# A two-layer graph attention kernel: the dense tiles of the graph two back move to the start of a turn, and the head values become one job

### What is the reference?

```python
# first layer, per graph: x is 512x128, adj 512x512 of 0 and 1, 4 heads of 32
row_zero = jnp.all(adj_mat == 0, axis=-1, keepdims=True)
adj = jnp.where(row_zero, jnp.float32(1e-06), adj_mat)
support = (inputs @ weight).reshape(b, n, H, D).transpose(0, 2, 1, 3)
logits = f1 + f2                       # f1, f2: support times weight_u, weight_v
w = jnp.where(logits >= 0, logits, NEG_SLOPE * logits)
masked = jnp.einsum('bhik,bkj->bhij', w, adj)
mask = masked != 0
attn = jax.nn.softmax(jnp.where(mask, masked, -jnp.inf), axis=3)
attn = jnp.where(mask, attn, 0.0)
out = jnp.einsum('bhij,bhjd->bhid', attn, support)
return jnp.tanh(out + bias + inputs @ proj_w.T + proj_b)     # heads side by side in out
# second layer: v, q, k are relu(x W^T + b), 512x128 each
scores = jnp.einsum('bih,bjh->bij', q, k)
h = jnp.clip(scores * mask, 0.0, CLAMP_HI) - NEG_PENALTY * (1.0 - mask)
out = jnp.einsum('bij,bjh->bih', jax.nn.softmax(h, axis=2), v)
# around them
x = _layernorm(x + layer0(x, adj)); x = _layernorm(x + layer1(x, adj))
```

### Which lines change?

The dense tiles of a turn stand in slots 0 to 3 and belong to the graph two back; the head tiles follow in slots 4 to 19. probT has five groups of four blocks, not two. The head values of all four heads are one job in slot 3 of the next turn: 16 matmuls over 512 columns each, where there were 64 over 128 columns. The transposes of the heads go into the bank of headsT in slot 5. Tanh, residual sum, centring, x1t, q, k, v and output scaling get slots of their own, in slots 7 to 19 of the turn, and there is one more turn at the end, which has dense tiles alone. The row sums of the next graph's adjacency are taken in slots 0 to 3, not 2 to 5. cap is in bf16 with two buffers and is made earlier in the turn; x_sb, v_sb and uv_row have one buffer.

```diff
-VALUES = {3: -1, 7: 3, 11: 7, 16: 11}
-UNITS = {0: 0, 4: 1, 8: 2, 16: 3}
-DENSE = 12
+DENSE = 0
+UNITS = {4: 0, 8: 1, 12: 2, 16: 3}
+VALUES = 3
+HEADS = 5
-LOGITS = {0: ((2, 0), (2, 1)), 1: ((2, 2), (2, 3)), 6: ((3, 0), (3, 1)), 7: ((3, 2),), 8: ((3, 3),),
-          9: ((H, 0),), 10: ((H, 1),), 11: ((H, 2),), 13: ((H, 3),),
-          15: ((H + 1, 0),), 16: ((H + 1, 1),), 17: ((H + 1, 2),), 18: ((H + 1, 3),)}
-ROUND = {0: (1, 0), 1: (1, 1), 4: (2, 0), 5: (2, 1), 10: (3, 0), 11: (3, 1), 16: (H, 0), 17: (H, 1)}
-EARLY_ROUND = {12: (H, 0), 13: (H, 1)}
-ROWSUMS = {2: (0,), 3: (1,), 4: (2,), 5: (3,)}
-ROW_SCALE = 7
-STATS2 = {17: ("o0", (0,)), 18: ("o1", (1,)), 19: ("o3", (2, 3))}
-WRITE_OUT = 8
+LOGITS = {4: (2, 0), 5: (2, 1), 6: (2, 2), 7: (2, 3), 8: (3, 0), 9: (3, 1), 10: (3, 2), 11: (3, 3),
+          12: (H, 0), 13: (H, 1), 14: (H, 2), 15: (H, 3),
+          16: (H + 1, 0), 17: (H + 1, 1), 18: (H + 1, 2), 19: (H + 1, 3)}
+ROUND = {0: (1, 0), 1: (1, 1), 8: (2, 0), 9: (2, 1), 12: (3, 0), 13: (3, 1), 16: (H, 0), 17: (H, 1)}
+ROWSUMS = {0: 0, 1: 1, 2: 2, 3: 3}
+ROW_SCALE = 9
+TANH = 7
+RESIDUAL = 10
+CENTRE = 14
+STATS2 = {5: ("o0", (0,)), 6: ("o1", (1,)), 7: ("o3", (2, 3))}
+WRITE_OUT = 15
-NEXT_JOBS = {3: "f2", 5: "f1", 7: "sp0", 8: "sp1"}
-PREV_JOBS = {4: "heads", 9: "x1t", 10: "q", 11: "k", 12: "v", 16: "o0", 17: "o1", 18: "o2", 19: "o3"}
+NEXT_JOBS = {3: "f2", 8: "f1", 9: "sp0", 10: "sp1"}
+DENSE_JOBS = {4: "o0", 5: "o1", 6: "o2", 7: "o3"}
+PREV_JOBS = {16: "x1t", 17: "q", 18: "k", 19: "v"}
 ...
-            def head_values(t, s):
-                h, p = (3, 1 - t.p) if s < 0 else (UNITS[s - s % NB], t.p)
-                pe.wait_ge(s_probT, t.tile(s) + 1)
-                if h == 0 and due(t.g):
-                    pe.wait_ge(s_headsT, t.g)
+            def head_values(t):
+                o = 1 - t.p
+                pe.wait_ge(s_probT, t.tile(-1) + 1)
+                if due(t.g - 1):
+                    pe.wait_ge(s_att, t.g - 1)
                 for b in range(NB):
-                    for i in range(NB):
-                        mm = nc.tensor.matmul(headsT[i * D:(i + 1) * D, h, :], support[p][:, b, h * D:(h + 1) * D],
-                                              probT[t.group(s)][:, i, b * P:(b + 1) * P],
-                                              start=(b == 0), stop=(b == NB - 1), tile_position=(0, i * D))
+                    for h in range(H):
+                        mm = nc.tensor.matmul(headsT[h * D:(h + 1) * D, :], support[o][:, b, h * D:(h + 1) * D],
+                                              probT[h][:, :, b * P:(b + 1) * P],
+                                              start=(b == 0), stop=(b == NB - 1), tile_position=(0, h * D))
                 mm.then_inc(s_value, 1)
 ...
             for t in turns():
                 for s in range(SLOTS):
-                    if s == DENSE:
-                        for r in t.due_now(s, LAG_T):
-                            flip_tile(t, r)
                     if t.has_tile(s):
-                        if DENSE <= s < DENSE + NB:
+                        if s < NB:
                             dense_scores(t, s, s - DENSE)
                         else:
                             head_scores(t, s, UNITS[s - s % NB], s % NB)
-                    if s in t.job and t.job[s] not in AFTER_FLIPS:
-                        side_job(t, s)
-                    if s != DENSE:
-                        for r in t.due_now(s, LAG_T):
-                            flip_tile(t, r)
-                    if t.job.get(s) in AFTER_FLIPS:
-                        side_job(t, s)
-                    if s in VALUES and t.has_tile(VALUES[s]):
-                        head_values(t, VALUES[s])
+                    for r in t.due_now(s, LAG_T):
+                        flip_tile(t, r)
+                    if s in t.job:
+                        side_job(t, t.job[s])
+                    if s == VALUES and t.prev:
+                        head_values(t)
+                    if s == HEADS and t.prev:
+                        heads_job(t)
```

More of the change, by code:

```diff
@@ L90 @@
-class Turn:
[L93 to L119, removed]
+NEXT_JOBS = {3: "f2", 8: "f1", 9: "sp0", 10: "sp1"}
@@ new lines, with __init__ @@
+DENSE_JOBS = {4: "o0", 5: "o1", 6: "o2", 7: "o3"}
+PREV_JOBS = {16: "x1t", 17: "q", 18: "k", 19: "v"}
+FIRST_JOBS = {0: "f2", 1: "f1", 17: "sp0", 19: "sp1"}
+class Turn:
+    def __init__(self, g, before):
+        self.g, self.p = g, g % 2
+        self.before = before
+        self.heads = 0 <= g < GRAPHS
+        self.prev = 1 <= g <= GRAPHS
+        self.dense = 2 <= g <= GRAPHS + 1
+        self.next = g < GRAPHS - 1
+        jobs = {}
+        if self.next:
+            jobs.update(FIRST_JOBS if g < 0 else NEXT_JOBS)
+        if self.dense:
+            jobs.update(DENSE_JOBS)
+        if self.prev:
+            jobs.update(PREV_JOBS)
+        self.job = dict(sorted(jobs.items()))
+        self.side_base = before.side_base + len(before.job) if before else 0
+        self.side = {name: self.side_base + i for i, name in enumerate(self.job.values())}
+        self.base = before.base + NB * before.dense + H * NB * before.heads if before else 0
@@ L124, in has_tile @@
             return self.prev
-        dense = DENSE <= s < DENSE + NB
-        return self.prev if dense else self.heads
+        return self.dense if s < NB else self.heads
     def due_now(self, s, lag):
@@ L133, in tile @@
     def tile(self, s):
[L135 to L139, removed]
+        return self.base + (s if s < NB or self.dense else s - NB)
     def head_tile(self, s):
-        return self.g * (H * NB) + (s if s < DENSE else s - NB)
+        return self.g * (H * NB) + s - NB
     def group(self, s):
[L147 to L153, removed]
+        return H if 0 <= s < NB else UNITS[s % SLOTS - s % NB]
     def unit(self, h):
@@ L160, in turns @@
 def turns():
-    for g in range(-1, GRAPHS + 1):
-        yield Turn(g, g % 2)
+    t = None
+    for g in range(-1, GRAPHS + 2):
+        t = Turn(g, t)
+        yield t
 def due(count):
-    return not isinstance(count, int) or count > 0
+    return count > 0
 def build(nc, x, xT, adj, w0, u0, v0, bias0, projT, proj_b, wvT, bv, wkT, bk, wqT, bq, out):
@@ L198, in build @@
         half = sb("half", [P, NB])
-        x_sb = [sb(f"x_sb{i}", [P, NB, F]) for i in range(2)]
+        x_sb = sb("x_sb", [P, NB, F])
         xT_sb = sb("xT_sb", [P, N])
@@ L204, in build @@
         adj_r = [sb(f"adj_r{i}", [P, NB, N], F32R) for i in range(2)]
-        cap = sb("cap", [P, NB, N])
+        cap = [sb(f"cap{i}", [P, NB, N], BF16) for i in range(2)]
         rowsum = sb("rowsum", [P, NB])
@@ L227, in build @@
         prob = [sb(f"prob{i}", [P, N]) for i in range(RING)]
-        probT = [sb(f"probT{i}", [P, NB, N]) for i in range(2)]
+        probT = [sb(f"probT{i}", [P, NB, N]) for i in range(H + 1)]
         scrap = sb("scrap", [P, N], BF16)
-        headsT_sb = sb("headsT_sb", [P, H, P])
+        headsT_sb = sb("headsT_sb", [P, N])
         recip = sb("recip", [P, NB, H])
@@ L262, in build @@
         flip = [ps(f"flip{i}", [P, N]) for i in range(2)]
-        headsT = ps("headsT", [P, H, P])
+        headsT = ps("headsT", [P, N])
         side = ps("side", [P, N])
@@ L268, in build @@
         s_weights = sem("weights_loaded")
-        s_x = [sem(f"x_loaded{i}") for i in range(2)]
+        s_x = sem("x_loaded")
         s_xT = sem("xT_loaded")
@@ L281, in build @@
         s_headsT = sem("headsT_copied")
+        s_heads = sem("heads_flipped")
+        s_att = sem("att_ready")
         s_side = sem("side_done")
@@ L339, in _ @@
                 if t.next:
-                    if due(t.xT_used):
-                        sp.wait_ge(s_side, t.xT_used)
+                    if t.heads:
+                        sp.wait_ge(s_side, t.before.side["sp1"] + 1)
                         sp.nop(nofuse=True)
@@ L361, in _ @@
                                      f_dram[q:q + 1, :, h, :].broadcast_to([P, NB, P])).then_inc(s_f2_all[q], 16)
-                    if t.fixed and g < 0:
+                    if g < 0:
                         load(wp[:, P:2 * P], projT)
@@ L375, in _ @@
                         sp.nop(nofuse=True)
-                    sp.dma_start(x_sb[q][:], rows(x, g + 1)).then_inc(s_x[q], 16)
-                if not t.fixed or g >= 2:
+                    sp.dma_start(x_sb[:], rows(x, g)).then_inc(s_x, 16)
+                if t.dense:
                     sp.wait_ge(s_out, g - 1)
@@ L402, in dense_scores @@
             def dense_scores(t, s, i):
-                pe.wait_ge(s_side_read, t.side["k"] + 1)
+                pe.wait_ge(s_side_read, t.before.side["k"] + 1)
                 pe.wait_ge(s_masked, t.tile(s) - RING + 1)
@@ L442, in side_job @@
                     pe.wait_ge(s_probT, t.tile(DENSE + int(name[1])) + 1)
-                    pe.wait_ge(s_v, t.g)
-                if name == "sp0" and t.fixed and t.g < 0:
+                    pe.wait_ge(s_v, t.g - 1)
```

(109 more changed lines are left out.)

96 lines of the change are left out of this document (22 added, 74 removed).

### Where does the old version spend its time?

How to read it: one execution, slowest core, us unless ns; L and a number is a source line. 1 busy time by engine, 2 the same in 40 slices (tenths; PEclk the granted TensorE clock), 3 DMA queues, 4 the chain that set the end, 5 groups by cost and what they waited for, 6 DMA issues and landing times. The chain is left out here.

```text
span 980.4 us, 19124 instructions
## 1 busy us (share of the span) xinstructions
PE 922.7 (94%) x6608; PEld 718.0 (73%) x6608; DVE 741.4 (76%) x1719; ACT 699.9 (71%) x1505; POOL 514.5 (52%) x342
## 2 busy tenths in 40 slices
PE   0899999999999999999999999999999999999955
PEld 0668787787878778787877878787787878777733
DVE  0666878787787878878787887878788787878744
ACT  2767877778787777878777787877778787776622
POOL 1564654555565455556545555654555565455311
PEclk9999999999999999999999999999999999999977
DMA  4221213120221311023131112313121121200000
GB/s 126 71 62 55 58 44 80 43 55 26 54 69 44 79 44 52 29 52 71 44 79 44 48 32 53 70 44 80 44 47 33 51 72 44 68 1 1 12 12 12
DMA packets 65568, 49.08 MB, mean 50 GB/s; under 512 B 2752, under 2 KB 55232, under 8 KB 65472
## 3 DMA queue, kind: packets, MB, share of 16 engines
q1 hardware_dynamic: 65472, 47.85, 18.7%
HBM read 42.60 MB, written 5.24 MB: 49 GB/s over the span
## 5 line engine op out<-in xcount | busy, mean ns | idle before, releaser
L799 POOL TENSOR_TENSOR w_lo<-w,w_hi 128x1024 fp32r<-128x1024 f32 x128 | 305.6, 2388 | 210.1 <-DVE w_hi L650 210.0
L397 PE MATMUL score<-adj_r,w_hi 128*128 128x512 f32 x1024 | 309.2, 424 | 1.4 <-POOL w_lo L799 1.4
L397 PE MATMUL score<-adj_r,w_lo 128*128 128x512 f32 x1024 | 281.9, 397 | 0.0
L554 ACT COPY probT<-flip 128x512 f32<-128x512 f32 x320 | 183.9, 575 | 131.2 <-PE flip L414 131.2
L614 DVE TENSOR_SCALAR zero_pen<-score 128x512 bf16<-128x512 f32 x256 | 175.9, 687 | 119.0 <-PE score L397 117.3
L543 ACT ACTIVATE prob<-neg_h,neg_max 128x512 f32<-128x512 f32 x256 | 184.4, 720 | 78.7 <-DVE neg_max L624 78.6
L397 PEld LDWEIGHTS score<-adj_r,w_lo 128*128 128x128 f32 x1024 | 193.4, 189 | 47.0
L565 ACT ACTIVATE w<-f_all,f,row_scale 128x512 f32<-128x512 f32 x256 | 202.7, 814 | 13.0 <-DMA f_all<-f_rows_dram 10.8
L397 PEld LDWEIGHTS score<-adj_r,w_hi 128*128 128x128 f32 x1024 | 175.8, 190 | 43.2 <-issue 16.3
L624 DVE CUSTOM_DVE_ANT_0 neg_h<-score,zero_pen 128x512 f32<-128x512 f32 x256 | 177.0, 691 | 33.4 <-DVE zero_pen L614 0.2
L414 PEld LDWEIGHTS flip<-ident,prob 128*128 128x128 f32 x1280 | 155.7, 140 | 62.4 <-issue 27.6
(11 more groups left out here) (64 smaller groups left out, 860.9 us busy)
## 6 DMA issues: line engine op xcount, KB each, us to landing
adj_sb<-in_adj SPq DMA_DIRECT2D x16, 1024.0 KB, 5.3
f_all<-f_rows_dram SPq DMA_DIRECT2D x64, 256.0 KB, 9.8
xT_sb<-in_xT SPq DMA_DIRECT2D x16, 256.0 KB, 2.9
x_sb<-in_x SPq DMA_DIRECT2D x16, 256.0 KB, 6.4
out<-out_sb SPq DMA_DIRECT2D x16, 256.0 KB, 2.4
f_rows_dram<-f_rows SPq DMA_DIRECT2D x16, 64.0 KB, 1.5
wp<-in_w SPq DMA_DIRECT2D x1, 64.0 KB, 1.9
uv_row<-in_v SPq DMA_DIRECT2D x1, 64.0 KB, 3.0
```

The costliest lines, as they stand in the source:

```text
L397: mm = nc.tensor.matmul(score[s % RING][:], part[:, b, i * P:(i + 1) * P], adj_r[t.p][:, b, :], start=(part is w_hi[k] and b == 0), stop=( ...
L554: nc.scalar.copy(probT[t.group(s)][:, s % NB, :], flip[s % 2][:]).then_inc(s_probT, 1)
L799: nc.gpsimd.tensor_tensor(w_lo[h % 2][:, part, :], w[h % 2][:, part, :], w_hi[h % 2][:, part, :].bitcast(F32), ALU.subtract).then_inc(s_lo, 1)
```

### How long did it take before?

| | before |
| --- | --- |
| median of 3 runs | 981.94 us |
| profiled execution, its own time | 982.33 us |
| its span, first to last instruction | 980.4 us |
| granted TensorE clock, mean | 0.988 |
| TensorE (PE) busy | 922.7 us, 94% |
| VectorE (DVE) busy | 741.4 us, 76% |
| ScalarE (ACT) busy | 699.9 us, 71% |
| GpSimd (POOL) busy | 514.5 us, 52% |

### What was expected?

The prediction took TensorE, busy 94% of the span, to bound the kernel. About 10 us gained over 15 turns plus 1 us at the nearly cancelling ends gave 971 us, range 958 to 984.

### Did it help?

Slower: a run takes 6.2% more time than it did.

The changed kernel takes 1043.93 us (median of four, 1040.56 to 1045.07) against 982.33 us for the kernel before in the same rounds. The ratio is 1.0619, with a 95% interval of 1.0593 to 1.0646: it is slower by 6.2%.

A forecast was written before the change was run, and what follows sets the result against it.

The forecast's parts named there:

- What TensorE does: TensorE, busy 94% of the span, loses little work; the head values as one job save 0.2 us a turn.
- The step that failed: In steady turns, no new TensorE waits are counted; the new order gains 0.3 to 0.7 us a turn.
- heads 0 and 1 are prepared earlier: Units 0 and 1 earlier, with two slots between k and the scores, gain 0.3 to 0.7 us a turn.
- a cost of turn 0: Turn 0 may lose 1 to 2 us: graph 1's row sums stand ahead of its first exponentials and wait for a load.
- The strongest way to the other side: VectorE in slots 10 to 15, about 2.6 us a slot against TensorE's 2.4: 0.5 us a turn lost, tail 7 us longer, 987 us.
- The gain: Steady turns: 0.2 us from the head values and 0.3 to 0.7 us from the order, together about 10 us.
- the equal count of streamed columns: Head values stay at 16,384 streamed column-passes a turn; 4.3 us in four jobs becomes one job of about 4 us.
- The ends: Start and tail nearly cancel, 1 us gained; the final head values and all behind them start 5 to 7 us later.
- The dense tiles missing from turn 1: Turn 1 loses four dense tiles, about 9 us of TensorE, but they come back in the tail.

The follow-up runs named there:

- two variants with shorter stalls: Changed kernel with adj_r and the bias sum ahead of rstd, 1011.69 us; changed kernel with only roundings ahead of masks in slots 8, 9, 12, 13, 1014.84 us.
- the fastest variant: Changed kernel with w_lo of head 3 ahead of adj_r and bias sum, row sums in slots 4 to 7, roundings ahead of masks in slots 8, 9, 12, 13: 955.40 us.

### Why was the prediction wrong?

It forecast 971 us with a range of 958 to 984, and faster with a chance of 0.76. The kernel became slower by 6.2%, to 1043.9 us.

**What TensorE does was judged about right; that it would be fed was assumed.** The prediction said that what the change does to the other engines counts only where TensorE would come to wait for them. The step that failed comes right behind: its sum puts these waits at nothing, and books 0.3 to 0.7 us a turn as gained, in part because heads 0 and 1 are prepared earlier. In the changed kernel TensorE stands idle 3.5 us in every steady turn, waiting for head 3, and loses another 1.6 us to the lower clock behind it.

Heads 0 and 1 are prepared earlier. Heads 2 and 3 are not. w_hi, the rounded weights of a head, has two buffers, so the rounding of head 3 cannot start before the last tile of head 1 is scored. In the kernel before, that was in slot 7, the rounding stood in slots 10 and 11, and four dense tiles lay between it and the scores of head 3 in slot 16. After the change it is in slot 11, the scores of head 3 still stand in slot 16, and slots 12 to 15 hold four head tiles and no side job, 2.31 us each or 9.2 us in all. In that time VectorE has two casts behind their masks and GpSimd two halves of w_lo of 2.4 us.

**The main cause is GpSimd's program order, which the new slots made dear.** Between the rstd of the first normalisation (one over the standard deviation) and w_lo of head 3 GpSimd makes adj_r and the bias sum for the next graph, 4.4 us of work that nothing needs before the next turn; and it gets to that only after waiting for the statistics, now in slot 10 where they were in slot 6. So w_lo of head 3 ended 3.5 us after TensorE had come free. With it put ahead of those two, and nothing else changed, the kernel took 996.1 us: 47.8 of the 61.6 us lost. With the two put ahead of rstd, so that they fill the wait for the statistics, it took 1011.7 us.

The order itself is old. In the kernel before, the same two steps stood ahead of w_lo of head 3 and cost nothing:

```profile
508.41 1.29 POOL L807 TENSOR_TENSOR xw<-xw,bias_row 128x512 f32<-128x512 f32 x1
514.53 2.37 POOL L799 TENSOR_TENSOR w_lo<-w,w_hi 128x1024 fp32r<-128x1024 f32 x1 [4.83 <-DVE w_hi L650]
517.53 2.36 POOL L799 TENSOR_TENSOR w_lo<-w,w_hi 128x1024 fp32r<-128x1024 f32 x1 [0.63 <-DVE w_hi L650]
```

GpSimd was through with them 4.83 us before w_hi came, and w_lo was complete at 519.89 us, 3.2 us before head 3 began on TensorE at 523.11 us.

The rest of the stall, 1.4 us a turn, comes from VectorE, which rounds w_hi behind the 1.5 us of masking in the same slot. With the casts ahead of the masks, on top of the other order on GpSimd and of later row sums, the time went from 982.2 to 955.4 us and the wait disappeared. With the casts ahead of the masks alone it was 1014.8 us.

**The clock made it dearer.** Behind each of the fourteen stalls of 3.5 us TensorE ran some 3 us at 1.2 GHz (from 611 to 615 us, behind one of them, the granted clock was 0.57 in the mean). What that costs is read from two variants with shorter stalls, in which the clock fell in some turns only: 60.2 and 58.6 us a turn with stalls of 2.15 us (4 of 14 turns), 60.4 and 58.9 us with stalls of 2.7 us (7 of 14), so 1.6 us a time. With stalls of 1.4 us it never fell. No term of the prediction had this.

**A smaller new wait was on ScalarE.** The prediction put the row sums of slots 0 to 3 down only as a cost of turn 0, 1 to 2 us. In every turn two of them, about 0.8 us each, stood ahead of the copy that the joint head values need, and TensorE waited 0.7 us; with the row sums in slots 4 to 7 and nothing else changed the kernel took 1032.3 us, 11.6 us less.

**The strongest way to the other side named the wrong step and the wrong size.** It had VectorE full in slots 10 to 15, 0.5 us a turn and 987 us in all. VectorE's lateness was real, but worth 1.7 us a turn once the rest was repaired (57.1 to 55.4 us), 1.4 of it the stall, and it acted through the deadline of w_lo, not by the load of the slots: with the same load and the casts of heads 2 and 3 moved ahead of the masks it was gone. The dearest part, the order of GpSimd's program, has no term in the prediction, though the page of the kernel before gives 2.4 us for one half of w_lo.

**The gain was there, and larger than forecast.** Without the new waits a turn takes 55.4 us, 1.8 us under the 57.2 us before, where the prediction had 0.5 to 0.9 us. Part of it is seen in the starts of jobs. x1t began 0.81 to 0.86 us after the start of the flip ahead of it, and begins 0.44 us after it in the fastest variant; q began 0.86 us after its flip and begins about 0.65 us after it; and four head value jobs occupied 4 times 1.01 us of TensorE, where one occupies 3.57 us. These parts make 1.1 us; the other 0.7 us was not traced to rows. Matmuls over 512 columns instead of 128 give hardly anything by themselves: with the old form in the one job the fastest variant took 957.1 instead of 955.4 us, as the equal count of streamed columns had let expect. The kernel before was not run with the casts ahead of the masks; its waits for w_lo were 1.4 us in all, so there was little of this kind to gain in it.

**The ends cancelled, with larger parts.** From the last head scores to the scaling of the heads there were 7.9 us before and 15.3 us after (933.75 to 941.6 us; 986.1 to 1001.4 us), and to the end 46.7 and 56.9 us: 10 us more, where 5 to 7 were forecast. The dense tiles missing from turn 1 gave about 9 us (an estimate from the 4.1 us of dense scores, four output jobs and four flips), and the first heads were scaled 3.5 us earlier, at 90.0 instead of 93.5 us. No stall of turn 0 can be seen in that.

The sum: from the changed kernel to the variant without its waits there are 88.5 us. The waits for w_lo account for 51.9 us (52.6 less the 0.7 that are left), those of the head values for about 10 us, and fourteen stretches at the lower clock at 1.6 us for about 22 us, an estimate; together 84 us, and the other 4 us were not traced. Against them stand the 26.9 us by which that variant is faster than the kernel before (982.3 us), and the difference is the 61.6 us measured.

### What carries over to other kernels?

When work is moved between slots, write down for each double buffer when it comes free, when its next content is wanted, and what stands between on each engine it passes through, engines at half load too: GpSimd was busy 49% of the span and still held TensorE up in every turn. On an engine with an in-order program, put what has a deadline in this turn ahead of what is for the next one. A side job in a stretch of slots is also time for the engines behind it: with one moved from slot 10 to slot 13 the stall of head 3 fell from 1.4 to 0.5 us, and one of 0.9 us appeared for head 2. Behind a stall look at the granted clock too, in more than one turn, since it did not fall behind each.

### What did the runs show of the hardware?

A VectorE operation of 128x16 elements took 2.23 us when GpSimd had begun a large one just before. In the variant with w_lo ahead of adj_r, VectorE and then GpSimd:

```profile
506.63 2.23 DVE L714 TENSOR_TENSOR f<-f_raw,row_scale 128x16 f32<-128x16 f32 x1
```

```profile
506.46 2.37 POOL L760 TENSOR_TENSOR w_lo<-w,w_hi 128x1024 fp32r<-128x1024 f32 x1 [0.90 <-DVE w_hi L608]
```

They end at 508.86 and 508.83 us. The same operation took 0.18 us in the kernel before at 504.33 us, beside a GpSimd operation of only 0.23 us. The casts behave alike, 0.69 us alone and 2.61 us beside GpSimd at 497.09 us of the kernel before. Such waits account for VectorE's 70 us of extra busy time in the changed kernel: in a stretch of four turns, 400 to 650 us, f1's scaling took 2.2 us instead of 0.18, the head scales 1.9 us instead of 0.18, and the four centrings 1.0 us each instead of 0.73, which makes 4.8 us a turn or 77 us in 16 turns. The Trainium skill states that these engines share a pair of ports, held exclusively for a whole instruction, on the page "SBUF — State Buffer", section "Who interferes with whom"; the trace agrees. It did not decide the stall: the fastest variant has such waits too (its zero test of the row sums takes 2.25 us) and does not stall TensorE in a steady turn.
